# Cross attention with per-head keys, queries and values in place of folded weight products, and a joint local softmax

**Profile.** The page is one execution under the profiler, slowest core; times in us unless marked ns, Lnnn a source line. Parts: engine busy times, 40 slices in busy tenths (PEclk is TensorE's granted clock), DMA queues, the critical chain, the costliest instruction groups (busy, mean ns, idle before and its releaser), DMA issues.

```text
span 189.1 us, 4253 instructions; the slowest of 8 cores (183.1 to 189.1 us)
## 1 busy us (share of the span) xinstructions
PE 163.4 (86%) x1483; PEld 137.0 (72%) x1483; DVE 124.9 (66%) x326; ACT 130.4 (69%) x361; POOL 99.5 (53%) x157
## 2 busy tenths in 40 slices
PE   7189999999999999997898998866969978988583
PEld 2066999899999999794585886856747758768472
DVE  0189846976796878899788446284697992373731
ACT  5123788998999987435779784845666997846732
POOL 1070694077557374258778855052278896340810
PEclk9859999999999999999879999998899999999879
DMA  4895000991000100000101100000010011000000
GB/s 105 213 277 177 5 0 2 264 292 39 0 3 14 61 3 2 0 2 16 42 0 31 29 3 0 3 0 0 0 40 19 2 28 31 5 0 3 0 28 28
DMA packets 10970, 8.37 MB, mean 44 GB/s; under 512 B 4763, under 2 KB 9670, under 8 KB 10950
## 3 DMA queue, kind: packets, MB, share of 16 engines
q1 hardware_dynamic: 10804, 7.91, 15.2%
q10 hardware_dynamic: 146, 0.20, 0.4%
HBM read 6.79 MB, written 0.26 MB: 37 GB/s over the span
## 4 chain that ended last, share of the span: by engine, by line
PE 61%; DVE 12%; ACT 9%; issue 7%; POOL 6%; DMA 4%; SPq 1%; ACTq 0%; POOLq 0%; DVEq 0%
PE bank L498 7%; PE bank L516 6%; PE bank L478 5%; PE bank L529 5%; PE bank L687 4%; PE bank L646 4%; DMA WkT<-in_wkT 4%; PE bank L489 4%; PE bank L657 3%; PE bank L717 3%; PE bank L621 3%; PE bank L431 3%; PE bank L578 3%; DVE ssc L1134 3%; ACT Pf L897 2%
## 5 line engine op out<-in xcount | busy, mean ns | idle before, releaser
L1321 POOL TENSOR_TENSOR Pr<-Pr,rc 128x512 f32<-128x512 f32 x16 | 17.1, 1068 | 20.8 <-DVE rc L1032 20.8
L1354 POOL TENSOR_TENSOR qr<-rab 128x512 f32<-128x512 f32 x16 | 20.2, 1280 | 12.5 <-DVE rab L1113 12.5
L826 ACT ACTIVATE Pr<-bank,mx 128x128 f32<-128x128 f32 x64 | 23.0, 398 | 0.6 <-DVE mx L1027 0.6
L1113 DVE TENSOR_TENSOR rab<-bank,RT 128x1024 f32<-128x1024 f32 x16 | 19.4, 1218 | 2.8 <-PE bank L578 1.7
L897 ACT ACTIVATE Pf<-bank,fb,rn 128x64 f32<-128x64 f32 x64 | 20.2, 417 | 1.0 <-POOL fb L1335 0.7
L498 PE MATMUL bank<-KT,QP 128*128 128x128 f32 x128 | 17.0, 276 | 0.0
L498 PEld LDWEIGHTS bank<-KT,QP 128*128 128x128 f32 x128 | 15.9, 191 | 0.4
L826 ACT ACTIVATION_READ_ACCUMULATOR Pr<-bank,mx 128x1 f32 x64 | 15.3, 239 | 0.0
L1038 DVE TENSOR_TENSOR PTl<-bank,PTh 128x512 fp32r<-128x512 f32 x16 | 11.0, 687 | 4.1 <-ACT PTh L818 3.0
L1341 POOL TENSOR_TENSOR Pf<-Pf,fr 128x256 f32<-128x256 f32 x16 | 9.7, 612 | 6.9 <-DVE fr L1149 6.9
L1142 DVE TENSOR_REDUCE fm<-bank 128x4 f32<-128x256 f32 x16 | 6.7, 421 | 9.6 <-PE bank L621 9.6
(11 more groups left out here) (163 smaller groups left out, 544.3 us busy)
## 6 DMA issues: line engine op xcount, KB each, us to landing
Wraw<-in_wqkv SPq DMA_DIRECT2D x2, 768.0 KB, 7.9
VX<-V SPq DMA_DIRECT2D x16, 64.0 KB, 2.1
W1raw<-in_w SPq DMA_DIRECT2D x2, 341.0 KB, 5.2
pack<-in_pack SPq DMA_DIRECT2D x1, 552.0 KB, 9.0
WqT<-in_wqT SPq DMA_DIRECT2D x2, 256.0 KB, 7.6
WkT<-in_wkT SPq DMA_DIRECT2D x2, 256.0 KB, 7.8
WvT<-in_wvT SPq DMA_DIRECT2D x1, 512.0 KB, 6.9
Wout<-in_wout SPq DMA_DIRECT2D x1, 512.0 KB, 8.0
```

The costliest lines, as they stand in the source:

```text
L826: last = act.activation(Pr[:, u4, i, :], sv[:, i, :], ACT.Exp, bias=mx[:, u4, i:i + 1], accum_out=sm[:, u4, i:i + 1])
L1113: return dve.tensor_tensor(rab[:, j % 2, w, :, :, :], src[:, None, :, :].to_broadcast([P, 2, FH, DH]), RT[:, j // pairs, w, :, None, :].to ...
L1321: pool.tensor_tensor(Pr[:, n % 4, :, :], Pr[:, n % 4, :, :], rc[:, n % 4, :, None].to_broadcast([P, 4, KEYS]), ALU.mult).then_inc(s_pn, 1)
L1354: last = pool.tensor_tensor(qr[:, j % 2, w, :, :].rearrange("p h (s d) -> p h s d", s=2), cos, sin, ALU.add)
```

**Old kernel.**

- time, median of 3 runs: 196.98 us (193.01 to 197.5)
- span of the profiled execution, slowest core: 189.1 us (cores: 183.1 to 189.1); its own total time is not listed apart
- busy, of the span: TensorE 163.4 us (86%), its weight loads 137.0, ScalarE 130.4 (69%), VectorE 124.9 (66%), GpSimd 99.5 (53%)
- 22 to 88 us: cross attention: of 66.0 us: TensorE 64.86, ScalarE 54.06, VectorE 51.19, GpSimd 37.10; clock 1.00
- 88 to 115 us: attention of layer 0: of 27.0 us: TensorE 24.49, ScalarE 21.72, VectorE 18.58, GpSimd 20.23
- 160 to 189 us: the end: of 29.0 us: TensorE 21.41, ScalarE 16.29, VectorE 12.75, GpSimd 8.40
- chain that ended last, by engine: TensorE 61%, VectorE 12%, ScalarE 9%, issue 7%, GpSimd 6%, DMA 4%
- ScalarE, exponentials of the cross scores: 64 x 398 ns and 64 accumulator reads x 239 ns, 38.3 us
- ScalarE, table loads for Gelu and back: 8 x 1283 ns

**Task.**

```python
# per batch entry, S = 64, DIM = 128; latents = layernorm(layernorm(x)), media = layernorm(ctx)
q = (ln @ Wq).reshape(B, Q, 16, 64).transpose(0, 2, 1, 3) * scale
kv = concatenate([xn, ln], axis=1) @ Wkv              # 128 rows: 64 context, 64 latent
k, v = split(kv, 2, axis=-1)                          # 16 heads of 64
sim = einsum('bhqd,bhfd->bhqf', q, k)                 # mask on context keys
out = einsum('bhqf,bhfv->bhqv', softmax(sim), v)      # -> (B, Q, 1024) @ Wout + bout
x = x + tanh(g_xattn) * out
# two layers on layernorm(x):
h = shift_token(x); q, k, v = split(h @ wqkv, 3)      # 8 heads of 64
q, k = l2norm(q) * qs, l2norm(k) * ks; q, k = rotary_xpos(q, k)
x = x + local_attention(q * 8, k, v) @ wo             # causal within the 64 tokens here
h = layer_norm(shift_token(x)) @ w1 + b1; a, g = split(h, 2)
x = x + (a * gelu(g)) @ w2 + b2
# result: x + tanh(g_ffn) * layers
```

**Change tried.** Cross attention is unfolded: keys, queries and values are computed per head from the transposed normalised rows with Wk, Wq and Wv, whose high parts ScalarE makes and whose low parts VectorE and GpSimd make. Scores, mixing and the output product are single fp32 products on tiles of 64, without split parts, so no high and low copies of probabilities and mixed rows are made. The units are now pairs. The local softmax of a pair runs as one: one maximum, one subtraction on VectorE into SBUF, one Exp over 512 columns, one sum, one scaling; queries and keys are both scaled by their inverse norms on GpSimd, which come from a power instruction there over 16 elements in place of Ln, Exp and Newton. The token shift becomes part of two evacuation copies. The copies of mixed values and the high parts of the layer weights are on ScalarE. ScalarE loads a table only when the next function needs another one. Banks, buffers and the order of every engine are new.

The core of the diff (functions that only go away stand in the section above):

```diff
+    "scores": [13, 24, 25, 29, 44, 52, 57, 58],
+    "values_mixed": [33, 47, 54, 60, 74, 75, 85, 91],
+    "cross_out": [38, 55, 62, 65, 83, 84, 93, 97],
+    "y_transposed": [61, 73, 90, 102, 127, 128, 141, 142],
+    "q_product": [76, 86, 94, 103, 130, 135, 144, 147],
+    "local_scores": [92, 100, 109, 114, 143, 151, 155, 160],
+    "gelu": [109, 115, 145, 147],
...
-    def queries(q):
-        s, hh, c = q // 8, q % 8 // 4, q % 4
-        bk = Q_BANK
-        if c == 0:
-            pe.wait_ge(s_KLl, 2 * s + 2)
-        if q < 4:
-            bk = (Q_BANK, Y_BANK[0])[q % 2]
-            wait(pe, s_Qe, q - 1)
-        else:
-            if q == 4:
-                pe.wait_ge(s_av, 4)
-            wait(pe, s_Qe, q)
-        for i in range(2):
-            for k, (l, r) in enumerate(((Ah, KLh), (Ah, KLl), (Al, KLh))):
-                last = nc.tensor.matmul(bank[bk][:, i * 256:(i + 1) * 256],
-                                        l[:, 8 * hh + 2 * c + i, :], r[:, s % 2, :, :],
-                                        start=(k == 0), stop=(k == 2))
-        last.then_inc(s_Q, 1)
...
+    def keys(i):
+        s, c = i // CHUNKS, i % CHUNKS
+        pe_on.wait_ge(s_kl, 2 * s + 2)
+        pe_on.wait_ge(s_xld, c // 4 + 1)
+        bk = BANK["keys"][i]
+        take(bk, (s_Ke, i + 1))
+        r, b = slice(c * P, (c + 1) * P), slice(4 * s, 4 * s + 4)
+        triple(bank[bk][:, :], (XWh[:, 0, r], XWl[:, 0, r]), (kvh[:, b, :], kvl[:, b, :])).then_inc(s_K, 1)
+    def queries(i):
+        s, cc = i // 4, i % 4
+        pe_on.wait_ge(s_kl, 2 * s + 2)
+        pe_on.wait_ge(s_xlp, cc // 2 + 1)
+        bk = BANK["queries"][i]
+        take(bk, (s_Qe, i + 1))
+        b = slice(4 * s, 4 * s + 4)
+        for k in range(2):
+            r = slice((2 * cc + k) * P, (2 * cc + k + 1) * P)
+            last = triple(bank[bk][:, k * 256:(k + 1) * 256], (XWh[:, 1, r], XWl[:, 1, r]),
+                          (kvh[:, b, SEQ:KEYS], kvl[:, b, SEQ:KEYS]))
+        last.then_inc(s_Q, 1)
+    def values(i):
+        b, hh = i // 2, i % 2
+        pe_on.wait_ge(s_kl, b // 2 + 1)
+        pe_on.wait_ge(s_xlp, 3 + hh)
+        bk = BANK["values"][i]
+        take(bk, (s_Ve, i + 1))
+        r = slice(hh * 512, (hh + 1) * 512)
+        triple(bank[bk][:, :], (kvh[:, b, :], kvl[:, b, :]), (XWh[:, 2, r], XWl[:, 2, r])).then_inc(s_V, 1)
+    def scores(m):
+        t, hh = m // 2, m % 2
+        s = t // 2
+        bk = BANK["scores"][m]
+        for e in range(2):
+            take(bk + e, (s_exp, 2 * m + e + 1))
+        pe_on.wait_ge(s_mr, 2)
+        pe_on.wait_ge(s_one, 1)
+        for b in range(2):
+            for e in range(2):
+                r, q = slice(64 * e, 64 * e + 64), slice(64 * b, 64 * b + 64)
+                cols = bank[bk + e][q, :].rearrange("p (c k) -> p c k", c=4)[:, :, 0:SEQ]
+                ctx_mask = mask_row[r, 2 * t + b:2 * t + b + 1, :].to_broadcast([64, 4, SEQ])
+                nc.tensor.matmul(cols, ones[r, 0:64], ctx_mask, start=True, stop=False, skip_group_check=True)
+        pe_on.wait_ge(s_Qe, 4 * s + 2 * hh + 2)
+        pe_on.wait_ge(s_Ke, CHUNKS * s + 4 * hh + 4)
+        for c in range(4):
+            for b in range(2):
+                for e in range(2):
+                    r, q = slice(64 * e, 64 * e + 64), slice(64 * b, 64 * b + 64)
+                    at = (t % 2) * P + 64 * b
+                    last = nc.tensor.matmul(bank[bk + e][q, c * KEYS:(c + 1) * KEYS],
+                                            QT[s][r, 4 * hh + c, at:at + 64],
+                                            KT[s][r, 4 * hh + c, 2 * (t % 2) + b, :],
+                                            start=False, stop=(c == 3), skip_group_check=True)
+        last.then_inc(s_S, 1)
...
-    def mixed(n):
-        t = 2 * (n // 8) + n % 4 // 2
-        pe.wait_ge(s_PTl, n + 1)
-        pe.wait_ge(s_KX, t + 1)
-        wait(pe, s_Yl, n - 1)
-        if n == 0:
-            pe.wait_ge(s_bv, 4)
-        for k, (l, r) in enumerate(((KXh, PTh), (KXh, PTl), (KXl, PTh))):
-            last = nc.tensor.matmul(bank[Y_BANK[n % 2]][:, :], l[:, t, n % 2, :], r[:, n % 2, :],
-                                    start=(k == 0), stop=(k == 2))
-        last.then_inc(s_Y, 1)
...
+    def values_mixed(m):
+        t, hh = m // 2, m % 2
+        for e in range(2):
+            pe_on.wait_ge(s_PTe[e], m + 1)
+        pe_on.wait_ge(s_Ve, 2 * (2 * t + 1) + hh + 1)
+        bk = BANK["values_mixed"][m]
+        take(bk, (s_Oe, m + 1))
+        for c in range(4):
+            for b in range(2):
+                for e in range(2):
+                    h = 2 * (4 * hh + c) + e
+                    q = slice(64 * b, 64 * b + 64)
+                    last = nc.tensor.matmul(bank[bk][64 * e:64 * e + 64, c * P + 64 * b:c * P + 64 * b + 64],
+                                            VT[t // 2][:, 2 * (t % 2) + b, h * DH:(h + 1) * DH],
+                                            PTs[:, (2 * m + e) % PT_RING, c, q], start=True, stop=True)
+        last.then_inc(s_O, 1)
+    def cross_out(m):
+        t, hh = m // 2, m % 2
+        pe_on.wait_ge(s_Oe, m + 1)
+        pe_on.wait_ge(s_wo, 16)
+        bk = BANK["cross_out"][t]
+        if hh == 0:
+            take(bk, (s_xa, t + 1))
+        for c in range(4 * hh, 4 * hh + 4):
+            last = nc.tensor.matmul(bank[bk][:, 0:DIM], OT[:, t % 2, c, :], Wout[:, c, :],
+                                    start=(c == 0), stop=(c == CHUNKS - 1))
+        last.then_inc(s_X, 1)
...
-    def mixed_low(n):
-        hh, b4 = n % 8 // 4, n % 4
-        dve.wait_ge(s_Ye, n + 1)
-        src = bank[Y_BANK[b4 % 2]][:, :].rearrange("p (h q) -> p h q", q=SEQ)
-        c = slice(b4 * SEQ, (b4 + 1) * SEQ)
-        dve.tensor_tensor(Yl[:, hh, :, c], src, Yh[:, hh, :, c].bitcast(fp32),
-                          ALU.subtract).then_inc(s_Yl, 1)
...
+    def values_evac(i):
+        b, hh = i // 2, i % 2
+        dve_on.wait_ge(s_V, i + 1)
+        dve.tensor_copy(VT[b // 4][:, b % 4, hh * 512:(hh + 1) * 512],
+                        bank[BANK["values"][i]][:, :]).then_inc(s_Ve, 1)
+    def mixed_out(m):
+        t, hh = m // 2, m % 2
+        act_on.wait_ge(s_O, m + 1)
+        act_on.wait_ge(s_X, 2 * (t - 1))
+        act.activation(OT[:, t % 2, 4 * hh:4 * hh + 4, :], bank[BANK["values_mixed"][m]][:, :],
+                       ACT.Copy).then_inc(s_Oe, 1)
+    def layer_weights_high(i):
+        kind, l, c = LAYER_PIECES[i]
+        act_on.wait_ge(s_S, 2 * PAIRS if l else 0)
+        if kind == "qkv":
+            act_on.wait_ge(s_lw[l], 16)
+            r = slice(c * INNER, (c + 1) * INNER)
+            last = act.activation(Wh[l][:, r], raw[:, l * 3 * INNER + c * INNER:l * 3 * INNER + (c + 1) * INNER],
+                                  ACT.Copy)
+        else:
+            act_on.wait_ge(s_mw[l], 16)
+            last = act.activation(W1h[l][:, :], W1raw[:, l, :], ACT.Copy)
+        last.then_inc(s_wh, 1)
...
-    def exps_f(i):
-        j, e = i // 2, i % 2
-        act.wait_ge(BI[e], j + 1)
-        wait(act, A["pt"], j - 1)
-        for c in range(4):
-            last = act.activation(Pf[:, j % 2, c, e, :], bank[5 + e][:, c * SEQ:(c + 1) * SEQ], ACT.Exp,
-                                  bias=fb[:, j % 2, c, e:e + 1],
-                                  scale=rn[:, j % 2, 2 * c + e:2 * c + e + 1])
-        last.then_inc(E[e], 1)
-    def norms_inverse(j):
-        act.wait_ge(A["cl"], j + 1)
-        act.activation(rl[:, :], ss[:, j % 2, :], ACT.Ln, scale=NEWTON_SCALE).then_inc(A["ln"], 1)
-        act.wait_ge(A["ln"], j + 1)
-        wait(act, A["sc"], j - 1)
-        wait(act, E[1], j - 1)
-        act.activation(rn[:, j % 2, :], rl[:, :], ACT.Exp, scale=-0.5).then_inc(A["y0"], 1)
...
+    def maxima_f(j):
+        dve_on.wait_ge(A["sc"], j + 1)
+        b = BANK["local_scores"][j]
+        sv = banks[:, b:b + 2, 0:256].rearrange("p e (c k) -> p c e k", c=4)
+        dve.tensor_reduce(fm[:, j, :].rearrange("p (c e) -> p c e", e=2), sv, AX.X, ALU.max,
+                          negate=True).then_inc(A["mx"], 1)
+    def scores_shifted(j):
+        dve_on.wait_ge(s_S, PAIRS)
+        dve_on.wait_ge(A["mx"], j + 1)
+        dve_on.wait_ge(A["pt"], j - 1)
+        b = BANK["local_scores"][j]
+        sv = banks[:, b:b + 2, 0:256].rearrange("p e (c k) -> p c e k", c=4)
+        m = fm[:, j, :].rearrange("p (c e) -> p c e", e=2)[:, :, :, None].to_broadcast([P, 4, 2, SEQ])
+        dve.tensor_tensor(Pf[:, j % 2, :, :, :], sv, m, ALU.add).then_inc(A["sh"], 1)
+    def exps_f(j):
+        act_on.wait_ge(A["sh"], j + 1)
+        table_for("exp_and_others")
+        act.activation(Pf[:, j % 2, :, :, :], Pf[:, j % 2, :, :, :], ACT.Exp).then_inc(A["e"], 1)
+    def inverse_norms(j):
+        pool_on.wait_ge(A["ss"], j + 1)
+        pool.tensor_tensor(rn[:, j, :], ss[:, j, :], mhb[:, 0:16], ALU.pow).then_inc(A["rn"], 1)
+    def scaled(w, j, of, to):
+        pool_on.wait_ge(A["rn"], j + 1)
+        pool_on.wait_ge(A[of], j + 1)
```

(165 more changed lines are left out.)

1417 lines of the change are left out of this document (572 added, 845 removed), and 4 rows, old and new, of tables (A, M).

**Estimate beforehand.** TensorE was taken to bound the cross stage before and after, so gains had to come from other engines and overlap: 197 us less 14 gained plus 4 for GpSimd gave 187 us, range 176 to 199.

**Effect.** New time over old: 1.0137, so slower.

The changed kernel takes 195.57 us (median of 20 runs), the kernel before 193.7 us beside it: ratio 1.0137, 95% interval 1.0091 to 1.0183. The change makes the kernel slower by 1.4%, about 2.7 us; the forecast was 187 us from a base of 197 us. Medians are of all executions, while ratios and intervals leave out those in which part of the chip was granted a lower clock, so the two need not agree.

A forecast was written before the change was run, and what follows sets the result against it.

The forecast's parts named there:

- the 4 us for GpSimd: Power and second scaling on GpSimd: some 2.2 us more per pair, for which 4 us were added back to the time.
- The rival: Both layers' attention: GpSimd bounds four pairs at over 8 us each; 201 us; slower by over 2% given 0.13.
- The likeliest case: Whole kernel: 14 us gained, 4 us taken back for GpSimd, 187 us; faster by over 2% given 0.71.
- The 14 us of gain: Whole kernel: 4 us from earlier scores, 6 from overlap around 80 to 115 us, 4 from shorter local softmax chains.
- shorter local softmax chains: Local softmax of later tiles: shorter chains gain 4 us.
- Scores 4 us earlier: Start of the cross stage: without the products ahead of them, scores start some 4 us earlier, counted as 4 us gained.
- TensorE bounds the cross stage: Cross stage, 22 to 88 us: TensorE is busy for 64.86 of 66 us, and unfolding doesn't relieve it.
- 56 us of cross products: TensorE in the cross stage: about 48 us plus some 8 for weight products before, again 56 us after.
- ScalarE's relief: ScalarE: 15 us less for exponentials, 6.4 us less for table loads, and the Ln and Exp go.
- the joined exponentials: ScalarE: 64-column exponentials of 20.2 us give way to eight of about 0.65 us, 15 us less.

**Why the prediction was wrong.**

The main cause first. The change makes the inverse norms of a pair with one power instruction on GpSimd, which takes 2.91 us for 16 elements, and adds a 1.04 us scaling of the queries there. GpSimd then needs 8.6 us for each of eight pairs in place of about 6.1 and was busy 32.65 of 35 us in the attention of the second layer. The two attention stages grew by 14.5 us in the median of the eight cores, more than was gained elsewhere. With the power cut to 2 of the 16 elements (0.70 us; the others a constant) and nothing else altered, the changed kernel took 179.93 us, 6.6% less than the kernel before (ratio 0.9341) in place of 1.4% more: the power's excess costs about 15 us. Put into the kernel before, the same power made that one 12.3 us slower (ratio 1.0639). The measured 195.57 us lies inside the stated range of 176 to 199 us, but the forecast was 10 us less than its base of 197, and the change made the kernel 2.7 us slower.

1. **The step that failed: the 4 us for GpSimd.** The prediction priced the power right in kind: from 555 ns for one element and 703 for two it took 2.6 us for sixteen, where these two figures give 2.8, and 2.2 us more per pair for GpSimd. Measured were 2.91 us and some 2.5 us per pair. That is 20 us over eight pairs (17.6 by its own 2.2), of which it charged 4, on no row; the runs put the term near 15. GpSimd was the only engine that the change loaded. It was already busy for 16.91 of 19 us in the densest stretch of the second layer's attention, though only for 23.06 of 32.8 us over the whole of that stage (core 3). Even so, most of the addition came through. Three runs show it: of 17.7 us taken from the power 15.4 came back, of 8.3 us taken out by leaving the queries unscaled 8.0 came back (ratio 0.9722, some 3 us to either side), and of the 16 us that the power added to the kernel before 12.3 showed.

2. **The rival named the mechanism.** It said that GpSimd bounds both layers' attention at over 8 us per pair, costs 9 us in each and ends at 201 us. In the median of the eight cores the stages grew from 33.9 to 41.8 and from 32.7 to 39.3 us, 14.5 us in all, and the time was 195.57 us. The likeliest case charged 4 us where the same text had a price of 18.

3. **The 14 us of gain: about right in sum, not in its parts.** With the power made small, which leaves GpSimd 6.4 us per pair against 6.1 before, the kernel is 12.7 us faster than the kernel before (0.0659 of 193.3 us). In the median of the cores 6.7 us of this came up to the first layer and 4.5 us between the layers (17.4 to 12.9 us). How much is owed to fewer table loads and how much to the new order wasn't tried. The 4 us for "shorter local softmax chains" didn't come: with the small power the attention stages took 34.4 and 32.2 us against 33.9 and 32.7. That the sum came out near 14 is in part luck.

4. **Scores 4 us earlier: wrong, and harmless.** The first maxima of the cross scores came later, at 25.7 in place of 20.9 us on core 7, since the keys began only at 14.88 us, after a wait of 4.79 us for the low part of the rows, and then ran at half clock: 512-column products started 0.43 us apart. Ahead of the copy that this low part needs, ScalarE had waited 3.40 and 1.45 us for weights from memory. Still the last maxima came at 62.8 in place of 67.0 us, and the first layer began 5.0 us earlier in the median of the cores. Warm-up products that held the clock at the first keys changed the time by an amount within the noise (ratio 1.0059, interval 0.9988 to 1.013, against 1.0137); the rows of the second half weren't there any sooner. So neither the half clock there nor the late start is what the change lost by.

5. **TensorE bounds the cross stage: right.** The prediction counted 56 us of cross products on either side. Up to the first layer TensorE was busy 67.95 of 69 us before (9 to 78 us) and 60.03 of 61 us after (14 to 75 us), on core 7. These stretches hold more than the cross products, so the 56 us themselves weren't measured. Over the whole span its busy time went from 163.4 to 159.1 us.

6. **ScalarE's relief: right in size.** The forecast named 15 us for the joined exponentials and 6.4 for table loads; ScalarE's busy time fell by 25 us, from 130.4 to 105.3. What this bought by itself no run shows. It left ScalarE room, which the power on GpSimd didn't use: with Ln and Exp on ScalarE and a Newton step of four operations of 0.22 us on GpSimd, placed behind ScalarE's copies, the complete kernel took 186.86 us, ratio 0.9709 (0.9532 to 0.9887). GpSimd then has some 16 us less to do than with the power, of which 8.3 show: ahead of most of these Newton steps it waits 0.6 to 1.8 us for ScalarE's Exp.

The same repair with the Ln one or two places earlier in ScalarE's order gave 192.78 us, ratio 0.9991. There the Ln waited 1.54 us for VectorE's sums ahead of a copy that needed nothing of them; TensorE waited 1.77 us for that copy's bank, on every core, and then did sixteen products in 2.05 us on six cores and in 3.56 and 3.67 us on the other two, in place of 1.99. The Trainium skill, "PSUM — Partial Sum Buffer", section "Engine vs sequencer instructions", says that the queues of ScalarE, VectorE and GpSimd are strictly first in, first out; the trace agrees, with the copy at 80.08 in place of 77.33 us behind a wait that was none of its own.

**What to carry to other kernels.**

When a change relieves three engines and loads the fourth, price the fourth first: multiply its work per tile by the tiles and compare it with the stage's length, and if it was already busy for most of that (16.91 of 19 us in the densest stretch here), charge most of its addition to the time (15.4 of 17.7 and 12.3 of 16 us here). Compare stages over all cores before reading a gain from one: the core followed here was 3 us slower in one stage of the kernel before than six others. A cheap-looking instruction on a few elements can be the dearest in the chain, so fit its cost per element from two sizes in the trace and carry that figure through the sum unreduced. When work moves back to an in-order engine, its place in that engine's order can be worth as much as its length: here one or two places, behind the copies, made about 2.8% of the time (ratio 0.9709 against 0.9991, intervals 0.9532 to 0.9887 and 0.9948 to 1.0035).
